# Masking the lower score blocks by accumulating DMAs instead of by matmuls

### Which function is being tuned?

```python
e_struct = jnp.einsum('bid,bjd,rd->bijr', hidden, hidden, a_rel)
tenc = jax.lax.stop_gradient(jnp.cos(A_interval[..., None] * time_w))
e_time = jnp.einsum('bijt,rt->bijr', tenc, t_rel)
e = jax.nn.leaky_relu(e_struct + e_time, negative_slope=LRELU_SLOPE)
idx = jnp.clip(adj - 1, 0, 4)[..., None]
sel = jnp.take_along_axis(e, idx, axis=-1)[..., 0]
alpha = jnp.where((adj >= 1) & (adj <= 5), sel, NEG)
alpha = jax.nn.softmax(alpha, axis=-1)
...
x = _layernorm(x + jnp.einsum('bij,bjd->bid', alpha, hidden), axis=-1)
```

### Which lines change?

- Masks: a new mask_row, on GpSimd, adds the mask rows to the blocks two and more left of the diagonal where they lie in `leaky`, by one DMA from `bits` that casts and accumulates, three steps ahead of the tile. TensorE waits for its landing and only turns these blocks; the block next to the diagonal is masked by a matmul as before.
- Rounded x: x_hi is made by ScalarE (raise_x) instead of by GpSimd, which still makes x_lo, now after the norm's tiles.
- Maximum: the column maximum is turned by TensorE straight from a broadcast view into a free part of ps_o, ahead of attend; the spreading on VectorE is gone, and the reduction of it moves to the next step.
- Squares: ScalarE squares D*y - sum with a scale and a bias straight from the row sums, so row_mean is gone; the normaliser's scales are changed to suit, and check_batch has one more comparison.
- First guess: one instruction instead of two.
- The check of the last batch comes after the last normaliser.

```diff
+            def mask_row(q, loop):
+                c, half = q % TILES, q // TILES % 2
+                if c < 2:
+                    return
+                until_all(pool, loop, (bits_ready, q + 1, PAIR), (masked_ready, q - 1, PAIR))
+                pool.dma_start(blocks_of_row(half, c, 0, c - 1), bits[:, q % BITS_SLOTS, 0:(c - 1) * P].rearrange("p (a j) -> p a j", j=P),
+                               accum_op=ALU.add).then_inc(row_mask_added[q % BITS_SLOTS], 16)
+
             def split_x(g, loop):
...
-                pool.tensor_scalar(x_hi[:, half, c, 0:D], x_rows[:, g % PAIR, :], 1.0, 1.0, ALU.mult, ALU.mult).then_inc(x_hi_ready, 1)
...
             def step(q, loop):
+                if present(q + 3, loop):
+                    mask_row(q + 3, loop)
                 if present(q + CONVERTED, loop):
                     convert(q + CONVERTED, loop)
-                if present(q + SPLIT, loop):
-                    split_x(q + SPLIT, loop)
                 for c in APPLIED[q % TILES]:
                     g = q - q % TILES - TILES + c
                     if present(g, loop):
                         apply_norm(g, loop)
+                if present(q + SPLIT, loop):
+                    split_x(q + SPLIT, loop)
...
+            def raise_x(g, loop):
+                until(act, x_rows_loaded[g % PAIR // 2], 16 * (g // PAIR + 1), loop, 16)
+                until(act, o_ready, (g // TILES - 1) * TILES, loop, PAIR)
+                act.activation(x_hi[:, g // TILES % 2, g % TILES, 0:D], x_rows[:, g % PAIR, :], ACT.Copy).then_inc(x_hi_ready, 1)
...
-                until_all(act, loop, (mean_ready, q + 1, PAIR), (moments_ready, q, PAIR))
-                act.activation(squares[:], y[:, half, c, :], ACT.Square, bias=moments[:, half, c, 0:1],
-                               accum_out=moments[:, half, c, 1:2]).then_inc(moments_ready, 1)
+                until_all(act, loop, (y_ready, q + 1, PAIR), (squared_ready, q, PAIR))
+                act.activation(squares[:], y[:, half, c, :], ACT.Square, bias=row_sums[:, q % PAIR:q % PAIR + 1], scale=-float(D),
+                               accum_out=squared[:, half, c:c + 1]).then_inc(squared_ready, 1)
...
                     exponentials(q + 1, loop)
+                if present(q + SPLIT, loop):
+                    raise_x(q + SPLIT, loop)
                 if present(q - 3, loop):
                     row_squares(q - 3, loop)
...
             def column_maximum(n, loop):
                 until(dve, group_stored, (n + 1) * GROUPS, loop, 2 * GROUPS)
-                dve.tensor_reduce(column_max[:], maxes[:, n % 2, :], AX_X, ALU.max).then_inc(column_max_ready, 1)
-                until(dve, column_max_ready, n + 1, loop, 2)
-                dve.tensor_scalar(spread_max[:], ones[:], column_max[:, 0:1], None, ALU.mult).then_inc(spread_ready, 1)
+                dve.tensor_reduce(column_max[:, n % 2:n % 2 + 1], maxes[:, n % 2, :], AX_X, ALU.max).then_inc(column_max_ready, 1)
...
-                for a in range(c):
-                    pe.matmul(ps_sT[:, a, :], block_at(half, c, a), ident[:], is_transpose=True, start=True, stop=False)
-                    last = pe.matmul(ps_sT[:, a, :], bits[:, q % BITS_SLOTS, a * P:(a + 1) * P], ident_bits[:], start=False, stop=True)
-                last.then_inc(sT_ready, 1)
+                if c > 1:
+                    per_batch = 2 if c % BITS_SLOTS > 1 else 1
+                    until(pe, row_mask_added[c % BITS_SLOTS], 16 * (q // TILES * per_batch + (2 if c > 5 else 1)), loop, 32 * per_batch)
+                for a in range(c - 1):
+                    pe.transpose(ps_sT[:, a, :], block_at(half, c, a), ident[:])
+                a = c - 1
+                pe.matmul(ps_sT[:, a, :], block_at(half, c, a), ident[:], is_transpose=True, start=True, stop=False)
+                pe.matmul(ps_sT[:, a, :], bits[:, q % BITS_SLOTS, a * P:(a + 1) * P], ident_bits[:], start=False, stop=True).then_inc(sT_ready, 1)
...
             def attend(q, loop):
                 half = q // TILES % 2
                 until(pe, x_lo_ready, (q // TILES + 1) * TILES, loop, PAIR)
+                if q % TILES == 5 and present(q + 3, loop):
+                    until(pe, neg_max_ready, q // TILES + 2, loop, 2)
...
             def turn_maximum(n, loop):
-                until(pe, spread_ready, n + 1, loop, 2)
-                until(pe, ax_lo_ready, (min(n * TILES - 4 + PREP, ALL - 2) if loop is None else n * TILES - 4 + PREP) // 2 + 1, loop, PAIR // 2)
-                pe.transpose(ps_x[:, 0, 0, :], spread_max[:], ident[:]).then_inc(max_turned, 1)
+
+                until(pe, column_max_ready, n + 1, loop, 2)
+                until(pe, y_ready, n * TILES - 4, loop, PAIR)
...
+                pe.transpose(ps_o[:, 1, 0:P], column_max[:, n % 2:n % 2 + 1].to_broadcast([P, P]), ident[:]).then_inc(max_turned, 1)
```

More of the change, by code:

```diff
@@ L26 @@
 SCORE_LIMIT = 2.0 ** 78
+SQUARES_LIMIT = 2.0 ** 100
 INV_LOW = 2.0 ** -13
@@ L37 @@
 NEWTON_STEPS = 3
-NEWTON_OPS = 3 + 3 * NEWTON_STEPS
+NEWTON_OPS = 2 + 3 * NEWTON_STEPS
 PLACES = 7
@@ L146, in relation_attention @@
         maxes = sb("maxes", [P, 2, GROUPS])
-        column_max = sb("column_max", [P, 1])
-        spread_max = sb("spread_max", [P, P])
+        column_max = sb("column_max", [P, 2])
         neg_max = sb("neg_max", [P, 2])
@@ L151, in relation_attention @@
         stats = sb("stats", [P, 6])
-        moments = sb("moments", [P, 2, TILES, 2])
+        g_moments = sb("g_moments", [P, 2])
+        squared = sb("squared", [P, 2, TILES])
         row_sums = sb("row_sums", [P, PAIR])
@@ L217, in relation_attention @@
         adj_loaded = [sem(f"adj_loaded_{k}") for k in range(ADJ_SLOTS)]
+        row_mask_added = [sem(f"row_mask_added_{k}") for k in range(BITS_SLOTS)]
         mask_turned = [sem(f"mask_turned_{k}") for k in range(MASK_SLOTS)]
@@ L229, in relation_attention @@
         column_max_ready = sem("column_max_ready")
-        spread_ready = sem("spread_ready")
         max_turned = sem("max_turned")
@@ L240, in relation_attention @@
         y_ready = sem("y_ready")
-        mean_ready = sem("mean_ready")
-        moments_ready = sem("moments_ready")
+        squared_ready = sem("squared_ready")
         good_step = sem("good_step")
@@ L551, in _, with newton_rsqrt @@
         def _(dve):
-            def newton_rsqrt(k, result, value, tmp, scale=1.0 / D):
+            def newton_rsqrt(k, result, value, tmp, scale=1.0 / D ** 3):
                 if k == 0:
@@ L555, in newton_rsqrt @@
                 if k == 1:
-                    return dve.tensor_scalar(result.bitcast(I32), value.bitcast(I32), 1, None, ALU.logical_shift_right)
-                if k == 2:
-                    return dve.tensor_scalar(result.bitcast(I32), result.bitcast(I32), -1.0, RSQRT_MAGIC, ALU.mult, ALU.add)
+                    return dve.tensor_scalar(result.bitcast(I32), value.bitcast(I32), -0.5, RSQRT_MAGIC, ALU.mult, ALU.add)
+                if k % 3 == 2:
+                    return dve.tensor_tensor(tmp, result, result, ALU.mult)
                 if k % 3 == 0:
-                    return dve.tensor_tensor(tmp, result, result, ALU.mult)
-                if k % 3 == 1:
                     return dve.scalar_tensor_tensor(out=tmp, in0=tmp, scalar=-0.5, in1=value, op0=ALU.mult, op1=ALU.mult)
@@ L639, in column_maximum @@
                 until(dve, group_stored, (n + 1) * GROUPS, loop, 2 * GROUPS)
-                dve.tensor_reduce(column_max[:], maxes[:, n % 2, :], AX_X, ALU.max).then_inc(column_max_ready, 1)
-                until(dve, column_max_ready, n + 1, loop, 2)
-                dve.tensor_scalar(spread_max[:], ones[:], column_max[:, 0:1], None, ALU.mult).then_inc(spread_ready, 1)
+                dve.tensor_reduce(column_max[:, n % 2:n % 2 + 1], maxes[:, n % 2, :], AX_X, ALU.max).then_inc(column_max_ready, 1)
             def batch_maximum(n, loop):
                 until(dve, max_turned, n + 1, loop, 2)
-                dve.tensor_reduce(neg_max[:, n % 2:n % 2 + 1], ps_x[:, 0, 0, :], AX_X, ALU.max, negate=True).then_inc(neg_max_ready, 1)
+                dve.tensor_reduce(neg_max[:, n % 2:n % 2 + 1], ps_o[:, 1, 0:P], AX_X, ALU.max, negate=True).then_inc(neg_max_ready, 1)
             def invert(q, loop):
@@ L656, in add_x @@
                                          accum_out=row_sums[:, q % PAIR:q % PAIR + 1]).then_inc(y_ready, 1)
[L658 to L661, removed]
             def normaliser(q, place, loop):
@@ L669, in normaliser @@
                 half = n % 2
-                mean, var = moments[:, half, :, 0], moments[:, half, :, 1]
+                sums, var = row_sums[:, half * TILES:(half + 1) * TILES], squared[:, half, :]
                 if k == 0:
-                    until(dve, moments_ready, (n + 1) * TILES, loop, PAIR)
+                    until(dve, squared_ready, (n + 1) * TILES, loop, PAIR)
                 else:
@@ L677, in normaliser @@
                 else:
```

(48 more changed lines are left out.)

### Where does the old version spend its time?

How to read it: one execution, slowest core, us unless ns; L and a number is a source line. 1 busy time by engine, 2 the same in 40 slices (tenths; PEclk the granted TensorE clock), 3 DMA queues, 4 the chain that set the end, 5 groups by cost and what they waited for, 6 DMA issues and landing times.

```text
span 727.0 us, 18734 instructions
## 1 busy us (share of the span) xinstructions
PE 698.3 (96%) x5416; PEld 667.8 (92%) x5416; DVE 624.2 (86%) x1717; ACT 529.4 (73%) x1018; POOL 449.7 (62%) x514
## 2 busy tenths in 40 slices
PE   7799999999999999999999999999999999999794
PEld 7699999999989999899998999989999999999794
DVE  4787898989979998799987999799897999998775
ACT  5577777778777777777777777776877677777673
POOL 2656567484764858558484665747667394766940
PEclk9999999999999999999999999999999999999998
DMA  5975658587575966749476594856847486585612
GB/s 133 278 252 167 181 176 223 157 226 198 163 216 180 236 189 191 184 156 270 148 228 186 155 267 141 237 177 172 247 154 232 148 224 200 163 231 153 170 42 88
DMA packets 149757, 137.00 MB, mean 188 GB/s; under 512 B 84160, under 2 KB 133312, under 8 KB 149696
## 3 DMA queue, kind: packets, MB, share of 16 engines
q1 hardware_dynamic: 148384, 136.35, 65.1%
q10 hardware_dynamic: 1312, 0.01, 0.1%
HBM read 100.67 MB, written 16.78 MB: 162 GB/s over the span
## 4 chain that ended last, share of the span: by engine, by line
PE 82%; DVE 6%; issue 5%; POOL 3%; ACT 2%; DMA 0%; DVEq 0%; SPq 0%; POOLq 0%; ACTq 0%
PE ps_o L867 44%; PE ps_scores L845 25%; PE ps_sT L830 6%; PE ps_x L857 3%; PE ps_sT L831 3%; DVE pT_lo L612 3%; POOL y L423 1%; DVE probs L607 1%; DVE ax_lo L621 1%; POOL bits L409 1%; POOL x_hi L415 1%; ACT pT_hi L457 1%; DVE leaky L634 1%; DVE y L654 0%; ACT leaky L491 0%
## 5 line engine op out<-in xcount | busy, mean ns | idle before, releaser
L867 PE MATMUL ps_o<-x_hi,pT_hi 128*128 128x258 f32 x1024 | 299.2, 292 | 10.3 <-DVE pT_lo L612 6.2
L867 PE MATMUL ps_o<-x_hi,pT_lo 128*128 128x258 f32 x1024 | 290.5, 284 | 0.0
L867 PE MATMUL ps_o<-x_lo,pT_hi 128*128 128x258 f32 x1024 | 289.5, 283 | 0.0
L409 POOL TENSOR_SCALAR bits<-adj_rows 128x1024 bf16<-128x1024 int32 x128 | 140.1, 1095 | 189.9 <-PE ps_sT L831 170.6
L491 ACT ACTIVATE leaky<-ps_scores,steep_c 128x256 f32<-128x256 f32 (+2 forms) x192 | 111.7, 584 | 162.8 <-PE ps_scores L845 160.2
L867 PEld LDWEIGHTS ps_o<-x_hi,pT_hi 128*128 128x128 f32 x1024 | 194.4, 190 | 12.8 <-issue 7.2
L867 PEld LDWEIGHTS ps_o<-x_lo,pT_hi 128*128 128x128 f32 x1024 | 194.9, 190 | 0.6
L867 PEld LDWEIGHTS ps_o<-x_hi,pT_lo 128*128 128x128 f32 x1024 | 194.0, 189 | 0.0
L612 DVE TENSOR_TENSOR pT_lo<-probs,pT_hi 128x1024 fp32r<-128x1024 f32 x128 | 176.7, 1380 | 6.1 <-ACT pT_hi L457 4.6
L457 ACT ACTIVATE pT_hi<-probs 128x1024 fp32r<-128x1024 f32 x128 | 134.6, 1051 | 14.5 <-PE ps_o L867 14.5
L417 POOL TENSOR_TENSOR x_lo<-x_rows,x_hi 128x256 fp32r<-128x256 f32 x128 | 137.5, 1074 | 10.7
(11 more groups left out here) (80 smaller groups left out, 948.8 us busy)
## 6 DMA issues: line engine op xcount, KB each, us to landing
adj_rows<-in_adj_dram SPq DMA_DIRECT2D x128, 512.0 KB, 3.8
x_prep<-in_x_dram SPq DMA_DIRECT2D x64, 256.0 KB, 2.9
x_rows<-in_x_dram SPq DMA_DIRECT2D x64, 256.0 KB, 3.0
out_dram<-y SPq DMA_DIRECT2D x30, 512.0 KB, 3.8
maskT<-bits SPq DMA_TRANSPOSE x128, 2.9
out_dram<-y SPq DMA_DIRECT2D x1, 768.0 KB, 3.7
out_dram<-y SPq DMA_DIRECT2D x1, 256.0 KB, 3.1
a_cols<-in_L_gnn_a_rel_dram ACTq DMA_DIRECT2D x2, 2.5 KB, 3.2
```

The source lines that it names most:

```text
L409: pool.tensor_scalar(bits[:, j % BITS_SLOTS, :], adj_rows[:, j % ADJ_SLOTS, :], -1.0, MASKED, ALU.add, ALU.mult).then_inc(bits_ready, 1)
L867: last = pe.matmul(ps_o[:, q % 2, 0:DS], left[:, q % 2, a, :], right[:, half, a, :], start=(a == 0 and m == 0), stop=(a == TILES - 1 and m ...
```

### How long did it take before?

| | before |
|---|---|
| time, median of 3 runs | 729.56 us (727.75 to 731.39) |
| profiled execution: its time, its span | 728.81 us, 727.0 us |
| TensorE busy | 698.3 us, 96% |
| TensorE's weight loads (beside the matmuls) | 667.8 us, 92% |
| VectorE busy | 624.2 us, 86% |
| ScalarE busy | 529.4 us, 73% |
| GpSimd busy | 449.7 us, 62% |
| granted TensorE clock, mean | 0.991 |
| DMA | 149,757 packets, 137.00 MB, 188 GB/s |
| chain of waits, by engine | PE 82%, DVE 6%, issue 5%, POOL 3%, ACT 2% |

### Did it help?

Change in run time: +8.2%.

The changed kernel took 789.21 us (median of 4 runs, 787.63 to 793.28) beside 729.6 us before: ratio 1.0819, 95% interval 1.0793 to 1.0844. It is 8% slower.

What follows compares the result with a forecast made beforehand. TensorE, busy 96% of the span, was taken to bound the kernel: 729.6 us less 20 us of mask matmuls gives about 709, plus 7 us for DMA traffic and the turned maximum gives 716 us, 8 in 10 between 702 and 748.

Steps and rivals of the forecast that it cites:

- The saving on TensorE: In transpose_scores, 336 mask matmuls of 0.06 us drop off the chain: 20 us, so 729.6 becomes about 709 us.
- The price of the DMAs: On GpSimd, 96 accumulating DMAs that no row prices; at 1 to 3 us of GpSimd each they would fit.
- The piece count and the traffic: DMA engines, at 65.1%, get up to 43,008 small pieces; with the turned maximum this gives back 7 us.
- The maximum turned ahead of attend: TensorE waits for VectorE's column_max about 0.6 us in each of 16 batches, 10 us at most, some absorbed.
- The work taken from VectorE: VectorE loses the 19 us of row_mean and the 5 us of the spread maximum.
- The 128 copies given to ScalarE: ScalarE takes them at 0.50 us each, about 64 us on top of 529, 85% of a 700 us span.
- The way to the other side: GpSimd's 768-piece issue takes 5 us or more, or pieces queue behind 512 KB loads: about 750 us; slower by over 0.5%: 0.26.

### Why was the prediction wrong?

The main cause of the outcome: the 96 accumulating DMAs on GpSimd, with the conversions queued right behind them, hold up VectorE, which TensorE then waits for. With these DMAs left out of the changed kernel, and every wait of GpSimd kept, it took 711.0 us instead of 789.2; the mean of a comparison of 128 x 8 elements on VectorE fell from 2399 to 170 ns, and VectorE's busy time from 684.7 to 603.7 us.

- **The saving on TensorE** was forecast as 336 mask matmuls of 0.06 us, 20 us. This held: with all other parts of the change, the kernel took 729.0 us with the mask matmuls and 711.0 us without them and without DMAs, 18 us. Both of these kernels are bounded by TensorE, busy 96% of the span.
- **The price of the DMAs** is the step that failed. They were said to fit in GpSimd's idle time at 1 to 3 us each, and so they do: 1.09 us each, GpSimd busy for 62% of the span as before. But only GpSimd's own time, the DMA engines and the landing were counted; VectorE's share of the price was put at nothing, without a reason. VectorE, which was 86% busy, pays it: added to the old kernel alone, the DMAs made VectorE 57 us busier, though it had not one instruction more, and the kernel 5.7% slower (772.4 us). The trace of the kernel before had a sign of it that the prediction did not use: pT_lo (VectorE's subtraction of the rounded probabilities, 128 x 1024) took 1.22 us beside an idle GpSimd and 1.65 us where it met the conversion of the mask rows to bits and the rounding of x (x_hi), and the comparison 0.86 us instead of 0.17 where it met a conversion.
- **The piece count and the traffic** were forecast as up to 43,008 small pieces; it was 29,184 packets, as the blocks of every second batch lie side by side. They took 20.1% of the DMA engines. The same blocks copied onto themselves by DMAs of SyncE, under the same waits, cost 8 us (718.8 us). In the changed kernel TensorE hardly waited for the landing: 0.3 us of idle time in all ahead of the transposes of these blocks.
- **The maximum turned ahead of attend** was priced at 0.6 us a batch, at most 10 us. Without the DMAs it was right: 5.9 us of waiting in all. With them VectorE reaches the column maximum late, and TensorE waited 51.6 us. With the turn called behind attend (the matmuls of the probabilities with x), the changed kernel took 762.0 us, so its place costs 27 us there. Part of it is the clock: after 4.5 us of waiting the granted clock was 0.58 over the next 5.7 us, and an attend took 4.79 us instead of 2.96. The Trainium skill, "TensorE: Matmul & The Clock Gate", section "What's actually happening", has TensorE at 1.2 GHz after idling and at 2.4 GHz when busy; the trace agrees in direction, with these numbers. The DMAs and the turn's place don't add: DMAs alone +5.7%, the rest alone -0.35%, both +8.2%.
- **The work taken from VectorE** was forecast as 24 us. Its busy time fell by 20.5 us (from 624.2 to 603.7 us) without the DMAs and by 19 with all of the change but the masks. The 128 copies given to ScalarE took 0.41 us each, 52.6 us instead of the 64 us forecast.
- **The way to the other side** was named as a slow issue on GpSimd or pieces that queue behind loads, 750 us. The sign was right, the mechanism was neither: the issue took 1.5 us at most, and the DMAs landed after 4.6 us (median), inside the ten that they had. Its sum does not come out as it is worded, either: 0.3 us a step beyond the saving is 38 us on top of 729.6, thus 768; 750 is reached by 0.3 us a step on top of the 709 that has the saving in it. The range, up to 748 us, was too narrow for a cost that no row priced.

How VectorE is held is seen in the traces from outside, by which instructions grow and when they end. While GpSimd issued a DMA and ran the conversion behind it and x_lo (the remainder of x), pT_lo took 3.07 us (mean of 18 records) instead of 1.22. The large VectorE instructions that read PSUM kept their time: y (attend's result plus x, with one input in PSUM) took 61.9 us before and 62.0 us after, xT_lo (the remainder of the turned x) 41.9 and 41.8 us. Of those with both inputs in SBUF, pT_lo grew from 176.7 to 207.1 us. The Trainium skill, "SBUF — State Buffer", section "Who interferes with whom", says that an instruction of VectorE with two inputs in SBUF contends with a GpSimd instruction that reads SBUF, and this split by PSUM and SBUF agrees with it. It is not the whole split: with the DMAs added to the old kernel alone, a VectorE instruction with a single input, the tensor_scalar of mostly 128 x 8 elements for the normaliser's first guess, grew from 171 to 1312 ns.

The same section infers that tensor_tensor and the generation of descriptors stay out of each other's way, since they need different interfaces. The traces agree as far as they go: in the changed kernel, 14 comparisons started 0.3 to 0.4 us into a DMA's issue with a conversion queued behind it, and took 1.6 to 3.8 us, up to the end of a GpSimd instruction; the one that started 0.4 us into the last DMA's issue, with nothing queued behind it, took 0.17 us. The same was so at the last DMA of three other kernels with such DMAs: 0.17 us each time. In three records pT_lo had started within 0.05 us of the issue's start, and it kept its 1.22 us with a conversion behind. Nor does the adding in flight hold VectorE: seven records of pT_lo beside an idle GpSimd overlapped packets of these DMAs, and took 1.21 to 1.23 us. By these records, few as they are for an issue with nothing behind it (one place in each of four traces), what holds VectorE is GpSimd's next instruction, and the issue ahead of it makes the hold longer. Why the hold begins ahead of that instruction's own record is open, and whether the loss goes away when GpSimd runs nothing right behind a DMA was not measured over a whole kernel.

### What carries over to other kernels?

Before GpSimd is given a DMA, ask what GpSimd runs right behind it and what VectorE does meanwhile: here VectorE read both inputs from SBUF and was 86% busy, so it paid, and GpSimd's busy time did not show it. Work out the cost of a moved operation on every engine that shares something with its new host; a saving on the bounding engine counts only as far as the next engine's slack, here about 100 us of VectorE's idle time that was mostly short gaps. And when a small instruction of fixed size grows in the trace, as 128 x 8 elements from 0.38 to 2.40 us, something holds it; such instructions are a good probe for contention.

### What was not expected of the hardware?

- A DMA issued by GpSimd with nothing queued behind it did not hold VectorE (one place in each of four traces); with a conversion queued behind it, a comparison that needs 0.17 us and started 0.2 us ahead of the conversion's record was held to the conversion's end (1.61 us).
- The loss grows much less than the bytes moved: 46 us for 96 accumulating DMAs of one block each, 78 us for the same 96 with 3.5 blocks on average.
- The GpSimd instruction right behind the issue is long as well: the 95 conversions behind a DMA took 1454 ns on average and never less than 1333, the 33 others 1178 on average, the fastest 1038 ns. The record starts before the DMA's ends, so part of it may be waiting.
- 22 MB more of DMA traffic, plain copies issued by SyncE that brought the hardware queue to 77.9% of the DMA engines' time, cost only 8 us.
